# Two gate projections moved ahead of the first chunk's y sums in TensorE's list (SSD layers)

**Trace summary.** The page is one execution under the profiler, slowest core; times in us unless marked ns, Lnnn a source line. Parts: engine busy times, 40 slices in busy tenths (PEclk is TensorE's granted clock), DMA queues, the critical chain, the costliest instruction groups (busy, mean ns, idle before and its releaser), DMA issues. The chain is left out here.

```text
span 9161.4 us, 113555 instructions
## 1 busy us (share of the span) xinstructions
PE 7671.9 (84%) x24979; PEld 3520.1 (38%) x24979; DVE 7071.3 (77%) x9886; ACT 5026.4 (55%) x9545; POOL 4670.0 (51%) x2830
## 2 busy tenths in 40 slices
PE   4888878888888788887687999999787888788878
PEld 1333333333333333333232444444354444544435
DVE  3999999999999999997565888888513888488841
ACT  3555555555555555555102555555515888488851
POOL 0888888888888888885374000000001555255510
PEclk7999999999999999999898999999897888688889
DMA  2222222222222222222001000000043222222205
GB/s 86 88 93 91 94 93 93 92 91 93 94 92 94 91 93 93 93 93 90 10 0 46 10 10 1 10 1 1 3 147 110 72 75 76 74 72 76 75 3 184
DMA packets 365974, 642.25 MB, mean 70 GB/s; under 512 B 43338, under 2 KB 111510, under 8 KB 352822
## 3 DMA queue, kind: packets, MB, share of 16 engines
q1 hardware_dynamic: 365622, 638.61, 21.2%
HBM read 591.49 MB, written 46.99 MB: 70 GB/s over the span
## 5 line engine op out<-in xcount | busy, mean ns | idle before, releaser
L1076 POOL TENSOR_TENSOR m_seen<-m_state,m_c_wide 128x1024 f32<-128x1024 f32 x1024 | 2405.9, 2355 | 555.6 <-DVE m_state L984 533.4
L752 PE MATMUL m_y_ps<-m_seen,k_ident 128*128 128x512 f32 x4096 | 2098.8, 636 | 1.9 <-POOL m_seen L1076 1.9
L860 ACT ACTIVATE m_fade_ps<-m_dt,m_decay 128x512 f32<-128x512 f32 x2051 | 1396.3, 688 | 1163.5 <-DVE m_state L984 1157.5
L984 DVE TENSOR_TENSOR_SCAN m_state<-m_fade_ps,m_carried,m_driven 128x512 f32<-128x512 f32 x1536 | 1886.8, 1266 | 91.7 <-ACT m_fade_ps L860 91.7
L752 PEld LDWEIGHTS m_y_ps<-m_seen,k_ident 128*128 128x128 f32 x4096 | 794.1, 199 | 841.8 <-issue 774.0
L1536 ACT ACTIVATE at_weight<-at_score_ps,at_below 128x512 f32<-128x512 f32 x1024 | 703.5, 687 | 644.4 <-PE at_score_ps L1474 523.3
L959 DVE TENSOR_TENSOR m_driven<-m_dtu,m_b_ps 128x1024 f32<-128x1024 f32 x768 | 919.4, 1204 | 16.3 <-DVE m_state L984 12.5
L741 PE MATMUL m_b_ps<-m_bc,m_pick 128*128 128x512 bf16 x770 | 302.8, 400 | 583.2 <-DVE m_driven L959 582.5
L1561 DVE TENSOR_TENSOR at_w_low<-at_weight,at_w_high 128x512 f16<-128x512 f32 x1024 | 727.4, 710 | 35.2
L984 DVE TENSOR_TENSOR_SCAN m_state<-m_fade_ps,m_carried,m_pooled 128x512 f32<-128x512 f32 x512 | 633.0, 1267 | 48.3 <-ACT m_fade_ps L860 45.7
L1068 POOL TENSOR_TENSOR m_pooled<-m_dtu,m_b_copy 128x1024 f32<-128x1024 f32 x256 | 602.7, 2354 | 9.2 <-DMA m_b_copy<-rows_dram 9.0
(11 more groups left out here) (511 smaller groups left out, 14499.6 us busy)
## 6 DMA issues: line engine op xcount, KB each, us to landing
m_c_wide<-rows_dram SPq DMA_DIRECT2D x1027, 256.0 KB, 3.2
m_b_copy<-rows_dram SPq DMA_DIRECT2D x257, 256.0 KB, 4.0
f2x_ring<-in_L_ffn_weight SPq DMA_DIRECT2D x32, 1024.0 KB, 5.8
sf_wide<-sf_rows SPq DMA_DIRECT2D x32, 1024.0 KB, 4.4
sb_wide<-sb_rows SPq DMA_DIRECT2D x32, 1024.0 KB, 4.4
f3x_ring<-in_L_ffn_weight SPq DMA_DIRECT2D x32, 1024.0 KB, 5.6
normed_dram<-ln_normed SPq DMA_DIRECT2D x97, 256.0 KB, 2.0
m_normed<-normed_dram SPq DMA_DIRECT2D x66, 256.0 KB, 3.5
```

The source lines that it names most:

```text
L752: nc.tensor.matmul(y_ps[h][:], const.ident[:], seen[:, n % AHEAD, h, :], start=False, stop=(n == NS - 1)).then_inc(y_done, 1)
L860: nc.scalar.activation(fade_ps[k % BANKS][:], dt[v][:, h, :], ACT.Exp, scale=decay[:, h, n:n + 1]).then_inc(fade_done, 1)
L984: nc.vector.tensor_tensor_scan(state[:, n % AHEAD, h, :], fade_ps[(2 * n + h) % BANKS][:], source, carried[v][:, h, n:n + 1], ALU.mult, AL ...
L1076: nc.gpsimd.tensor_tensor(seen[:, n % AHEAD, :, :], state[:, n % AHEAD, :, :], c_wide[:, n % AHEAD, :].unsqueeze(1).to_broadcast([CH, HALV ...
```

**Old kernel.**

| what | value |
|---|---|
| time before, median of 3 | 9153.32 us (9152.64 to 9159.05) |
| the profiled execution's own time | 9163.12 us |
| its span | 9161.4 us |
| granted TensorE clock, mean over the span | 0.912 |
| PE busy | 7671.9 us (84%) |
| DVE busy | 7071.3 us (77%) |
| ACT busy | 5026.4 us (55%) |
| POOL busy | 4670.0 us (51%) |
| PE, 7200 to 7950 us (mostly `sf`) | 630.96 us of 750, granted clock 0.80 |
| DVE, same stretch | 551.35 us |
| ACT, same stretch | 534.75 us |
| POOL, same stretch | 362.33 us |

**Task.**

```python
zxbcdt = x @ in_proj                        # z: 256 columns (Z0, Z1), xbc: 384 (X0, X1, BC), dt: 4
z, xbc, dt = jnp.split(zxbcdt, [D_INNER, D_INNER + CONV_DIM], axis=-1)
conv = sum((xp[:, i:i + l, :] * conv_w[:, i] for i in range(K))) + conv_b
xbc = jax.nn.silu(conv)
y = _ssd(xh, dt, A, Bm, Cm) + xh * D[None, None, :, None]
yg = y.reshape(b, l, D_INNER) * jax.nn.silu(z)
yn = yg * jax.lax.rsqrt(jnp.mean(yg * yg, -1, keepdims=True) + EPS) * norm_w
return yn @ out_proj
```

**Patch.** In TensorE's list for a tile, Z0 moves from behind the first chunk's `chunk_out` to ahead of the second chunk's `chunk_in`; Z1 moves from behind the third chunk's `chunk_in` to ahead of the first chunk's `chunk_out`. The order of the seven projections among themselves, and so the rotation of their banks, stays.

```diff
                     chunk_in(t, k, 0)
                     if before:
                         chunk_out(t - 1, 1 - k, SUBS - 1)
-                    chunk_in(t, k, 1)
-                    chunk_out(t, k, 0)
                     if after_this:
                         prepare(t, "Z0", t + 1, 1 - k)
-                    chunk_in(t, k, 2)
+                    chunk_in(t, k, 1)
                     if after_this:
                         prepare(t, "Z1", t + 1, 1 - k)
+                    chunk_out(t, k, 0)
+                    chunk_in(t, k, 2)
                     chunk_out(t, k, 1)
                     if before:
                         mean_square(t, k, "MS", t - 1)
```

**Forecast.** The prediction took VectorE to set the pace in the two SSD stages. Its wait for the turned chunk, 0.54 us a tile, made 35 us over 64 tiles; some two thirds, 23 us, gave 9130 us, range 9100 to 9160 us.

**After the run.** New time over old: 1.0032, so close to no change.

The kernel got slower: 9183.55 us (median of 9 runs, 9180.14 to 9188.86) against 9154.59 us for the kernel before (9 runs, 9149.73 to 9159.05), a ratio of 1.0032 with an interval of 1.0022 to 1.0042. The profiled execution of the changed kernel has a span of 9183.8 us, 22.4 us more than before. (The trace of the kernel before comes from an execution of 9163.12 us, 8.5 us above that kernel's median; so differences of a few us between two traces are not clear of noise.) All of the difference lies in the two SSD loops: from the first to the last chunk's mask multiplication (L2566) `sf` took 785.6 us before (7051.9 to 7837.5) and 792.9 after (7050.3 to 7843.2), `sb` 781.9 (7970.2 to 8752.1) and 798.6 (7976.2 to 8774.8). That is 7.3 + 16.7 = 24.0 us.

What follows compares the result with a forecast made beforehand.

Steps and rivals of the forecast that it cites:

- Z0 and Z1 fit into the wait ahead of the y sums: TensorE's 1.61 us wait ahead of the first chunk's y sums takes both in; the sums start about when they do now.
- TensorE would reach the second chunk's sums some 2 us earlier: In each SSD tile, TensorE gets to these sums some 2 us earlier, until VectorE holds it at the last chunk.
- the idle time would move behind the third chunk's turn: TensorE's idle time in a tile moves there and its clock falls after it: X0 takes 1.93 us in such a tile.
- the strongest way to no gain: Low clock settles on X0 and third chunk's sums in every tile, next turn no sooner: 9155 to 9175 us.
- all that follows: TensorE's work behind the second chunk's sums also comes some 2 us earlier, until VectorE holds it at the last chunk.
- the weight of the low clock: Behind the moved idle time X0 and the tile's tail stay late, so only some two thirds of the gain comes back.
- slower: The outcome that the whole kernel loses time, given a chance of 0.10.
- two thirds of the waiting coming back: Of 35 us of VectorE's wait for the turned chunk over 64 tiles, some 23 us were counted as gain.
- the wait called untouched: VectorE's wait for ScalarE's first tap, 37.3 us in 26 waits, belongs to a VectorE-ScalarE chain the change leaves alone.
- the term of 35 us: VectorE's wait for TensorE's turned chunk in the SSD loops, 0.54 us a tile over 64 tiles, as the change's worth.

**Why the prediction was wrong.**

**The main cause.** The change moved the low clock, not only the matmuls. With Z0 and Z1 gone from behind the first chunk's y sums, TensorE stood idle for 2.67 us ahead of the second chunk's state sum (before, its gap of 1.61 us lay ahead of the first chunk's y sums), and then ran at 0.50 of the clock, for some 9 us in the tile read: an instruction of the mean of squares took 974 ns on average instead of 645, and the input projection X0 2.07 us in such a tile, against 1.12 at the full clock. That is work which ScalarE and VectorE wait for. ScalarE makes the convolution's first tap from X0, and VectorE waits for that tap and for each chunk that TensorE has turned. In such a tile VectorE waited 0.87 us for the last turn, 2.15 us for the first tap and 1.29 us for the next tile's turn, against 0.74, 1.20 and 0.54 us in a tile of the kernel before. 24 tiles with a slow X0 took 26.4 to 26.6 us, where a tile of the kernel before takes about 25. With four matmuls without a use in that gap, and the order of the change otherwise untouched, the kernel took 9157.33 us instead of 9183.55. So the low clock behind the gap is the loss. What the new order costs by itself is small: with its gap filled it is as fast as the kernel before (ratio 1.0004, 0.9994 to 1.0013), though 6.9 us slower than the old order with its gap filled by two matmuls (9150.44 us).

**Right:** that Z0 and Z1 fit into the wait ahead of the y sums and run at the full clock there; that TensorE would reach the second chunk's sums some 2 us earlier (2.2 us in the tiles compared); that the idle time would move behind the third chunk's turn; and that in such tiles the clock would fall and the tail would stay late. This was named as the strongest way to no gain.

**Wrong, "all that follows" some 2 us earlier, and the weight of the low clock.** The prediction was 9130 us, 9100 to 9160. It gave "slower" a chance of 0.10, put this way at 9175 us at most, and counted on two thirds of the waiting coming back. The lead of 2.2 us at the second chunk's sums was 1.6 us at the mean of squares, 0.7 at the last turn and gone at X0, which ended 0.95 us later than before. The gap could have been computed: the third turn ends some 3 us earlier after the tile's `skip`, VectorE's reading of the y banks (4.5 us behind its start, 7.6 before), but VectorE's state of the first chunk comes no sooner (7.15 us behind `skip` in both orders), since VectorE first has two convolution passes to do. That leaves 2.6 us of nothing. And the old trace showed the clock falling behind 1.61 us of idleness, so with a longer gap a fall in every tile was to be expected; in the new trace the mean of squares is slowed in all tiles but the last few. The prediction treated the low clock as a discount on the gain; it should have asked which instructions it would cover. Z0 moved alone shows that this is what counts: the mean clock in `sf` was 0.86 as in the change, its low stretch lay on the y sums, the third turn and Z1, and the time was 9157.91 us, no loss that can be told.

**Wrong, the wait called untouched.** The prediction left VectorE's wait for the first tap out of the sum, as a chain that the change leaves alone. But that chain begins with TensorE's X0. The wait rose from 104.7 to 122.6 us over both loops, two thirds of what the wait for the turned chunk rose by (41.9 to 68.5).

**Wrong, the term of 35 us.** The prediction priced VectorE's wait for the turned chunk, 0.54 us a tile, as time to be had. Hardly any of it is. With Z0 moved alone that wait fell from 24.0 to 8.2 us in `sf` and from 17.9 to 8.9 in `sb`, 24.8 us together, and the kernel was no faster (ratio 1.0004, 0.9994 to 1.0013). The traces say where the 24.8 us went: VectorE's convolution passes took 15.9 us more and its wait for ScalarE's first tap 7.2 us more. The pass behind X0 takes 1.67 us when it runs beside the two multiplications with which GpSimd normalises y (L2706), and 0.75 us when it runs alone. When TensorE is late, VectorE starts the pass later, GpSimd has worked on, and less of the pass lies beside the multiplications: behind a wait of 0.74 us for the last turn it takes 1.01 to 1.44 us. Take the wait away and it takes 1.67 us. The Trainium skill, "SBUF — State Buffer", section "Who interferes with whom", says that a VectorE instruction with two inputs in SBUF contends with a GpSimd instruction that reads SBUF; these passes have two such inputs, and the 1.67 us against 0.75 us agree. With GpSimd's multiplications cut to 8 columns the pass took 0.75 us in every tile, all passes together 53.3 us less, and the kernel 57 us less (9097.36 us). There the same move of Z0 gave 17.8 us (9097.36 to 9079.61), of which 11.8 lie in the two loops of the traces. That supports it, with a reservation: in this pair the move took away only 7.1 us of the waits for the turn, so it is not the same 24.8 us coming back.

**So** the gain that was counted on did not exist, and the cost that was discounted was the result. Filling the gap of the old order showed the same from the other side: the clock rose from 0.85 to 0.93 and the time stayed (9150.44 us, ratio 0.9995, 0.9986 to 1.0005).

**What to carry to other kernels.**

Before moving work out of one gap, draw the gap that it leaves behind: where the trace shows that the clock falls after such an idle time, look which instructions would come next and who waits for them. The mean clock says little: the old order lost next to nothing to its low stretch, and here one that covered X0 made a tile some 1.5 us longer. And a wait of the engine that sets the pace is worth its length only if what follows doesn't stretch when it starts earlier: compare the durations of the same instruction behind a wait and without one.

**What was not expected of the hardware.**

- The clock did not fall behind every idle time: in the kernel after, the y sums behind 1.07 us of idleness stayed at the full clock (0.68 us for four), in a tile of the kernel before those behind 1.61 us did not (1.20 us). In another, behind 1.64 us, they still ran at the full clock (0.68 us), and the projection behind them took 2.07 us. Two neighbouring tiles with gaps of 2.67 and 2.66 us had low stretches of about 9 us and about 4 us, and in `sb` long and short tiles alternated to the end. Why one tile recovers sooner was not tried. The Trainium skill, "TensorE: Matmul & The Clock Gate", Part 1, says that the clock has two levels, 1.2 and 2.4 GHz; the windows agree, with 0.50 and 1.00.
- Cutting GpSimd's two multiplications a tile, 77.4 us busy in `sf`, from 512 to 8 columns made the whole kernel 57 us faster, though GpSimd is the least busy of the four engines in that stretch (362.33 us of 750). Of the 57 us, 53.3 lie in VectorE's convolution passes.
